# A two-layer attention and mixture-of-experts kernel: its tokens put in another order in memory, so that a partition's rows lie together

**Trace summary.** The page is one execution under the profiler, slowest core; times in us unless marked ns, Lnnn a source line. Parts: engine busy times, 40 slices in busy tenths (PEclk is TensorE's granted clock), DMA queues, the critical chain, the costliest instruction groups (busy, mean ns, idle before and its releaser), DMA issues.

```text
span 999.8 us, 15714 instructions
## 1 busy us (share of the span) xinstructions
PE 844.0 (84%) x3786; PEld 590.8 (59%) x3786; DVE 359.2 (36%) x1054; ACT 312.9 (31%) x845; POOL 491.3 (49%) x383
## 2 busy tenths in 40 slices
PE   2969997867878988999999999840889999999960
PEld 2637754644545665666666666520856667777750
DVE  4642256722222322332333333235261443344442
ACT  4312211212222333333333333311511224444530
POOL 4017777776644654665566666440217324333320
PEclk9889998989999999999999999975599999999995
DMA  9349983469997897888888888989203415333348
GB/s 354 163 190 374 385 289 111 151 192 272 270 232 175 186 220 192 184 182 174 188 185 185 186 184 186 211 174 267 81 18 119 137 24 95 64 67 50 56 77 178
DMA packets 110404, 175.73 MB, mean 176 GB/s; under 512 B 13584, under 2 KB 82832, under 8 KB 107960
## 3 DMA queue, kind: packets, MB, share of 16 engines
q1 hardware_dynamic: 68944, 116.16, 37.8%
q0 software_dynamic: 36768, 54.39, 29.1%
q10 hardware_dynamic: 4608, 4.20, 1.8%
HBM read 94.50 MB, written 80.19 MB: 175 GB/s over the span
## 4 chain that ended last, share of the span: by engine, by line
PE 32%; POOL 29%; issue 18%; DMA 14%; DVE 4%; ACT 1%; SPq 1%; POOLq 0%; DVEq 0%; ACTq 0%
POOL accs L574 18%; POOL xg L566 11%; DMA accs<-yb,xb 9%; PE banks L871 7%; PE banks L897 5%; PE banks L714 2%; PE banks L696 2%; PE banks L738 2%; PE banks L687 1%; PE banks L856 1%; PE banks L944 1%; PE banks L648 1%; PE banks L1013 1%; PE banks L1017 1%; PE banks L882 1%
## 5 line engine op out<-in xcount | busy, mean ns | idle before, releaser
L574 POOL DMA_INDIRECT accs<-yb,xb x198 | 310.7, 1569 | 316.6 <-ACT yb L1152 280.2
L871 PE MATMUL banks<-wgu,xt 128*128 x636 | 237.8, 468 | 0.3 <-ACT xt L1140 0.3
L1568 DVE SCALAR_TENSOR_TENSOR hid<-sg,xb,banks 128x176 f32<-128x176 f32 x198 | 78.6, 397 | 385.1 <-ACT sg L1146 385.1
L566 POOL DMA_INDIRECT xg<-tok,slot_int x160 | 157.0, 981 | 93.7 <-issue 50.4
L897 PE MATMUL banks<-wd,ht 88*128 88x256 f32 x636 | 185.8, 386 | 2.4 <-DMA wd<-in_wdn 1.9
L1140 ACT COPY xt<-banks 128x256 f32<-128x256 f32 x198 | 73.8, 373 | 277.5 <-PE banks L856 277.5
L856 PE MATMUL banks<-cst,xb 128*128 128x128 f32 x396 | 110.4, 281 | 40.4 <-DMA xb<-xg 39.8
L897 PEld LDWEIGHTS banks<-wd,ht 88*128 88x128 f32 x636 | 98.4, 195 | 43.7 <-issue 28.1
L871 PEld LDWEIGHTS banks<-wgu,xt 128*128 128x128 f32 x636 | 97.9, 193 | 36.3 <-issue 21.6
L856 PEld LDWEIGHTS banks<-cst,xb 128*128 128x128 f32 x396 | 56.2, 143 | 96.4 <-DMA xb<-xg 57.1
L882 PE MATMUL banks<-cst,hid 128*88 128x128 f32 x396 | 108.6, 275 | 0.0
(11 more groups left out here) (211 smaller groups left out, 884.1 us busy)
## 6 DMA issues: line engine op xcount, KB each, us to landing
xb<-xg SPq DMA_DIRECT2D x198, 144.5 KB, 3.3
wd<-in_wdn SPq DMA_DIRECT2D x159, 176.0 KB
accs<-zeros SPq DMA_DIRECT2D x20, 544.0 KB, 12.0
xg<-blank_rows SPq DMA_DIRECT2D x7, 1156.0 KB, 20.4
wgu<-in_wgu SPq DMA_DIRECT2D x20, 352.0 KB, 5.0
accs<-yb,xb POOLq DMA_INDIRECT x198, 4.9
wgu<-in_wgu SPq DMA_DIRECT2D x1, 2816.0 KB, 26.4
gu<-in_wgu SPq DMA_DIRECT2D x1, 2816.0 KB
```

What stands on the lines that cost most here:

```text
L566: pool.indirect_dma_start(xg[n], bass.IndirectOffsetOnAxis(ap=(slot_int1 if n else slot_int)[:, t, k:k + 1], axis=0), tokw[:, t, :], None) ...
L574: pool.indirect_dma_start(accs[a], bass.IndirectOffsetOnAxis(ap=xb[:, g % RING, ROW_ID:ROW].bitcast(U32), axis=0), yb[:, g % YB_RING, :], ...
L871: mm = pe.matmul(bank[2 + g % 2][:, 0:2 * F0], xt[:, g % 2, k, :], w[:, bass.ds(expert[g], 1), k, :].rearrange("p a n -> p (a n)"), start= ...
L1568: v.scalar_tensor_tensor(out=hb_[:, g % 2, :], in0=sg[:, g % 2, :], scalar=weight, in1=bank[2 + g % 2][:, F0:2 * F0], op0=ALU.mult, op1=AL ...
```

**Starting point.**

| | us |
|---|---|
| median of 3 runs | 1002.59 (993.84 to 1004.2) |
| the profiled execution, whole | 1001.71 |
| its span in the profile | 999.8 |
| PE busy | 844.0 (84%) |
| POOL busy | 491.3 (49%) |
| DVE busy | 359.2 (36%) |
| ACT busy | 312.9 (31%) |

**Computes.**

```python
x = L0_attn_x                                   # (4, 512, 256)
xn = layernorm(x)
x = x + linear_attention(xn) + moe0(xn)         # no causal order: sums over all 512 keys of a batch
xn = layernorm(x)
x = x + gated_linear_recurrence(xn) + moe1(xn)  # runs along the 512 tokens of a batch
return x
# moe0: 32 experts, 8 for each token; moe1: 8 experts, 2 for each token
# moe(x) = sum over chosen experts e of w_e * down_e(silu(gate_e(x)) * up_e(x)) + shared(x)
```

**Patch.** The rows in HBM are numbered anew. The host writes the input with the tokens of each batch in the order (position in chunk, chunk) instead of (chunk, position in chunk), and turns the result back. In layer 0 partition p then holds rows 4 p to 4 p + 3 of a batch in its four tiles; in layer 1 partition p holds rows 16 p to 16 p + 15. So every call of `rows_by_chunk` is one DMA over 128 partitions, each with its tiles' rows one behind the other in HBM, where it was four DMAs of 32 partitions with rows of 1 KB that lie 32 KB apart. Waits count 16 for each DMA, so their values go down by a factor of four. The loads of the input and the stores into `accs[0]` keep their count and get pieces of 4 KB. The row numbers in the constants follow. Blocks, experts, engines and the order of the instructions stay.

```diff
-        def by_chunk(a, b):
-            return a[b * SEQ:(b + 1) * SEQ, :].rearrange("(i s) w -> s i w", s=CH)
+        def by_chunk(a):
+            return a[0:T, :].rearrange("(p i) w -> p i w", i=NT)
...
-                sp.dma_start(acc[:, 4 * c:4 * c + 4, :], x_nat[blk(c), :].rearrange("(j p) d -> p j d", p=P))\
+                sp.dma_start(acc[:, 4 * c:4 * c + 4, :], x_nat[blk(c), :].rearrange("(p j) d -> p j d", j=4))\
...
             def rows_by_chunk(dst, src, tiles, done):
-                for b in range(BATCH):
-                    sp.dma_start(dst[b * CH:(b + 1) * CH, tiles, :], by_chunk(src, b)[:, tiles, :]).then_inc(done, 16)
+                sp.dma_start(dst[:, tiles, :], by_chunk(src)[:, tiles, :]).then_inc(done, 16)
...
-                sp.dma_start(accs[0][blk(b), :].rearrange("(j p) d -> p j d", p=P), acc[:, 4 * b:4 * b + 4, :])\
+                sp.dma_start(accs[0][blk(b), :].rearrange("(p j) d -> p j d", j=4), acc[:, 4 * b:4 * b + 4, :])\
...
                 sp.wait_ge(fin_added, q + 1)
-                for b in range(BATCH):
-                    sp.dma_start(by_chunk(out, b)[:, 4 * q:4 * q + 4, :],
-                                 acc[b * CH:(b + 1) * CH, 4 * q:4 * q + 4, :]).then_inc(stored, 16)
-            sp.wait_ge(stored, 16 * NBLK * BATCH)
+                sp.dma_start(by_chunk(out)[:, 4 * q:4 * q + 4, :], acc[:, 4 * q:4 * q + 4, :]).then_inc(stored, 16)
+            sp.wait_ge(stored, 16 * NBLK)
...
-    c[:, C_NAT0:C_NAT0 + NT] = p[:, None] + P * tile
-    c[:, C_NAT1:C_NAT1 + NT] = (p // CH * SEQ + p % CH)[:, None] + CH * tile
+    c[:, C_NAT0:C_NAT0 + NT] = tile // 4 * SEQ + 4 * p[:, None] + tile % 4
+    c[:, C_NAT1:C_NAT1 + NT] = NT * p[:, None] + tile
...
+def _by_place(a):
+    return np.ascontiguousarray(a.transpose(0, 2, 1, 3).reshape(T, D))
...
-        "x_nat": a["L0_attn_x"].reshape(T, D),
+        "x_nat": _by_place(a["L0_attn_x"].reshape(BATCH, NCH, CH, D)),
```

More of the change, by code:

```diff
@@ L1184, in rows_by_chunk @@
             def rows_by_chunk(dst, src, tiles, done):
-                for b in range(BATCH):
-                    act.dma_start(dst[b * CH:(b + 1) * CH, tiles, :], by_chunk(src, b)[:, tiles, :]).then_inc(done, 16)
+                act.dma_start(dst[:, tiles, :], by_chunk(src)[:, tiles, :]).then_inc(done, 16)
             act.wait_ge(added_to[3], 16 * adds_to(3))
@@ L1260, in _ @@
                 act.wait_ge(fin_added, q + 1)
-                for b in range(BATCH):
-                    act.dma_start(by_chunk(out, b)[:, 4 * q:4 * q + 4, :],
-                                  acc[b * CH:(b + 1) * CH, 4 * q:4 * q + 4, :]).then_inc(stored, 16)
+                act.dma_start(by_chunk(out)[:, 4 * q:4 * q + 4, :], acc[:, 4 * q:4 * q + 4, :]).then_inc(stored, 16)
         @block.vector
@@ L1592, in _ @@
             for q in range(NBLK):
-                dve.wait_ge(sums_early[q], 16 * 2 * BATCH)
+                dve.wait_ge(sums_early[q], 16 * 2)
                 tiles = slice(4 * q, 4 * q + 4)
@@ L1599, in sum_up @@
                 tiles = slice(4 * c, 4 * c + 4)
-                dve.wait_ge(sums_late[c], 16 * 2 * BATCH)
+                dve.wait_ge(sums_late[c], 16 * 2)
                 link(v.tensor_tensor(acc[:, tiles], acc[:, tiles], sum_a[:, tiles], ALU.add))
@@ L1770, in _ @@
             dve.wait_ge(y_added, NBLK)
-            dve.wait_ge(fin_early, 16 * BATCH)
+            dve.wait_ge(fin_early, 16)
             for q in range(NBLK):
@@ L1777, in _ @@
                 tiles = slice(4 * q, 4 * q + 4)
-                dve.wait_ge(fin_in[q], 16 * BATCH)
+                dve.wait_ge(fin_in[q], 16)
                 v.tensor_tensor(acc[:, tiles], acc[:, tiles], fin_b[:, tiles], ALU.add).then_inc(fin_added, 1)
@@ L1873 @@
     got = run_bass_kernel_spmd(nc, [arrays], core_ids=[0]).results[0]["out"]
-    return np.ascontiguousarray(got.reshape(BATCH, SEQ, D))
+    return _by_place(got.reshape(BATCH, CH, NCH, D)).reshape(BATCH, SEQ, D)
```

**After the run.** The edit saved 1.2% of the run time.

The kernel takes 990.62 us (median of 16 executions, 985.03 to 996.11) where the one before takes 1003.36 in as many beside it: a ratio of 0.9883, 95% interval 0.9863 to 0.9904 (of the means, without the one execution of before that stood in a slower state; the medians alone give 0.9873). So the two profiles differ by 8.7 us only.

What follows compares the result with a forecast made beforehand. PE fills the long middle, so gains were sought where moved transfers are on the chain that ended last: 0.5 + 6 + 3.5 + 5.5 + 5.8 = 21.3 us off 1001.7 gives 980.4, by the median 981; own range 973 to 988.

Steps and rivals of the forecast that it cites:

- What a full DMA engine moves: Loads of `accs`: 32 partitions per DMA, not pieces alone, halve the rate to 203 GB/s; 128 partitions would give 390.
- Reading back: Loads of `accs[0]` and `accs[1]` closing layer 0: six adds end at 672.6 instead of 678.8, 6 us gained, bounds 2.5 and 9.5.
- The second case: Rival, 26%: adds stay starved because a burst of longer pieces holds their rows as long; 12 us gained, 991.
- the sum: Layer 0's last six adds, from 635.55 on: 5.8 + 6.5 + 6.5 + 5.5 + 4.6 + 4.4 us, plus 5 x 0.75 between them.
- `sum_a` and `sum_b`: After layer 0's last landing: DVE's first add, 7.5 us behind it before, gains 3.5 us, bounds 1 and 4.5.
- `fin_a`: Closing layer 1: the add beside this load lands at 952.5, not 957.96; last landing 5.5 us earlier, bounds 2 and 7.5.
- `fin_b` and output: After the last add: loads and sums gain 5.2 us, the last store 0.6; bounds together 1 and 6.5.
- Start: Third token load at the kernel's start: tokens and the engines behind it gain 0.5 us, bounds 0 and 1.2.
- collide: Rival, 6%: rows 16 KB apart meet in the same part of HBM, layer 1's adds slow down; 9 us slower, 1012.
- Faster loads: Rival, 7%, denied these: 203 GB/s is what `accs` gives, only saved issues remain, 1 + 1 + 2 us; 998.
- The starved adds: Rival, 26%: engines move more, but longer pieces hold adds' rows as long as four short ones did; 12 us, 991.
- the first case: The main forecast, 61%: faster loads also let adds beside them land sooner; 981, own range 973 to 988.

**Why the prediction was right and wrong.**

**What a full DMA engine moves: right.** The range of 32 partitions halves the rate; 390 GB/s was between 375 and 420. Narrow loads of the new order showed that neither the order in HBM nor the piece does it. The Trainium skill gives about 218 GB/s for 32 partitions and 436 for 128, as the limits that long transfers come near (SBUF — State Buffer, § Door 1: The DMA port swizzle); 213 and 420 agree.

**Reading back, 6 us: failed, 0.65 measured.** "each burst in which an add's rows can be held up lasts 1.4 us and not 2.4", and so adds of 5.8, 6.5 and 6.5 while `accs[0]` comes in. Measured from 640 to 652 us were 6.7 to 7.1 in this trace, 7.0 to 8.0 as medians of the four with the same code there (before 8.2). But for the last, a step is through no sooner than before, and the rate of the loads alone does not say how long an add is held: 512 KB in one DMA hold it nearly as long as narrow DMAs do, at either length of piece, while 128 KB at a time over the same range let it land after 5.1 to 5.8. So the change gave back with the one DMA much of what it won by the range. The narrow ones need not be a counterexample: SP issues 128 KB each 0.43 us, which is 300 GB/s, and alone they are served at some 210, so that they would pile up; over all partitions they are served alone at up to 342. That last step is worked out from rows, and no run shows the pile itself; whether the size, the distance in time or the fuller engines count stays open too. The second case had the place and the price (2.5 us, if adds stay slow), but laid it to the length of pieces, and this was not it.

Yet, added up, the adds met the sum. The six that it counts, in this trace at 636.35, 644.24, 652.02, 660.46, 669.11 and 673.72 us, landed after 7.2, 6.7, 7.7, 4.2, 3.7 and 4.4 us: 33.8 together, where the sum has 33.3 and the trace of before 39.3. That is luck: the first three came out too long, and the last three, near the end of the loads or behind it, nearly as much too short. What failed is "with 0.75 us from landing to next issue as now". These waits have 4.3 of the 5.5 us by which the last landing is later than 672.6: 8.0 us pass in them and not 5 x 0.75, and 4.5 of these at one place, from the landing at 664.62 to the issue at 669.11, where POOL is at the other accumulator's add. There DVE comes in, which I had not counted at all: its early sums, here 2.7 us earlier (662.76 for 665.45), met an add at its start, and POOL lost 2.6 us on it (4.14 for 1.55), 1.2 more than before. The first of the six starts 0.8 us late besides. In the trace of the kernel with the sums behind the adds the six took 34.4 us and the waits between them 5.4.

**`sum_a` and `sum_b`, 3.5 us: failed, about 0.** "`sum_b` (started 3.3 us before by ACT) still takes half the engines for 2.2 us, then `sum_a`'s first quarter is alone: 3.7 us plus 0.2." The quarter took 7.6, and alone 4.43. The rate was right; what failed is the share of the two queues. `sum_b` had all the engines for 3.4 us after `sum_a`'s issue, where I gave about 1 us to the first bytes and half the engines from then on. A smaller part, about 1 us, went to `sum_a`'s own later quarters, which were issued within 1.4 us and came in partly beside the first: the four landed at 685.7, 687.1, 688.3 and 689.6. And the first sum is not the end of this stage: when it came 3 us sooner, the second quarter was late next.

**`fin_a`, 5.5 us: right, 4.0 + 0.9 measured.** `fin_a` needed 7.9 us from its issue and not 5.4, and the add landed half a microsecond behind it, 8.16 us after its issue and not 6.6 (before, it landed 1 us ahead of `fin_a`'s last DMA). The five adds behind it are 4.4 us apart (4.57 assumed).

**`fin_b` and output, 5.8 us: right, 5.0.** From the last landing to the end pass 13.3 us (13 foreseen, 18.7 before). The first stretch at 111 GB/s is a start of about 2 us; I had given 1.

**Start, 0.5 us: not seen.** The load lands after 7.23 us and not 8.10, and DVE starts at 10.55 instead of 11.54. But the first scatter comes at 76.52 (75.30 before); over the fourteen profiles, thirteen of them with the same code up to there, it lies between 74.1 and 76.9, so a term of half a microsecond can't be told here. The same holds for the 1.5 us lost between the first sum and layer 1's first add, a stage of 129.9 to 133.6 us in the fourteen.

**Rivals.** Layer 1's adds without loads beside them take 3.5 to 4.2 us (before 3.8 to 4.0): rows 16 KB apart do not collide. Faster loads were to be had. The starved adds, at 26%, are what the adds from 640 to 652 us show, and 991 was the time; closing layer 1 went by the first case. Whether that 991 was met for its reasons is open: it has 5.0 us for layer 0 and 6.5 for layer 1; the two profiles give 1.0 and 9.9 (two misses that cancel), the times with layer 0 alone narrow 4.7 and 7. The time lies in the range from 973 to 996, above the 988 of the forecast's own, and the kernel is faster, to which I had given 0.84.

**What to carry to other kernels.**

Spread a load over all 128 partitions before thinking of its pieces: that alone took 203 GB/s to 342, and long pieces in large DMAs to 420. Where latency-bound indirect adds run beside it, a transfer that moves faster may bring nothing: hand it out in small DMAs with some distance, beside which an add landed after 5.1 to 5.8 us and not 7.0 to 8.0, and keep the large DMA for what is waited for. Which of size, distance and fuller engines does it is open, and the time gained by this alone was not clear of noise. Look at what else becomes ready sooner: DVE's early sums met one add, and POOL lost 2.6 us. And a part that is wanted early must not be issued behind a large load that is still running, though that one is in another queue; held back, the next part is what is late.

**What the runs showed of the hardware that I had not expected.**

- POOL's issue of an indirect add takes up to 5.8 us instead of 1.55 beside DVE's sums of two operands in SBUF; behind a wait that keeps them apart it is 1.55 for each of layer 0's last adds.
- One DMA of 512 KB holds the adds beside it for 7.0 to 8.0 us, four of 128 KB with the same bytes over the same partitions for 5.1 to 5.8, with pieces of `acc` of 1 KB and of 4 KB alike.
- The loads of `fin_b`, issued from 977.8 us on, need about 2 us to come up: 111 GB/s at a DMA share of 0.64 from 978 to 980 us, 375 in the next 2 us.
- Two loads of 2.1 MB on SP's and ACT's queue, issued 2.8 us apart, did not share the engines evenly: for 3.4 us the later one moved nothing, while the earlier moved 1.29 MB.
